# A two-layer transformer megakernel: the experts' weights are requested after the paged loop's last gathers instead of after those of its sixth group

## What was changed

SyncE waits for the semaphores `overlay2` and `overlay3` at 16 * 10 each, where it waited for `overlay1` at 16 * 10, before it requests the two parts of the weights. These are groups 2 and 6, and 3 and 7, counted from 0; before, it was groups 1 and 5. Nothing else is changed.

```diff
@@ -2351,7 +2351,8 @@
             sp.wait_ge(sem("lin_scaled"), 16)
             sp.wait_ge(sem("lin_mem"), 4)
-            sp.wait_ge(sem("overlay1"), 16 * 10)
+            sp.wait_ge(sem("overlay2"), 16 * 10)
+            sp.wait_ge(sem("overlay3"), 16 * 10)
             by_expert = wE_d.rearrange("(e p) f -> p e f", p=P)
             sp.dma_start(w_high, by_expert[:, LOW:NE + 1, :]).then_inc(sem("ld_wE"), 16)
             sp.dma_start(w_low, by_expert[:, 0:LOW, :]).then_inc(sem("ld_wE_low"), 16)
```

## What the kernel has to compute

```python
# paged attention: B, T, D = (16, 4, 256) by its setup; here 32 sequences of 32 tokens
k_blocks = k_blocks.at[blk, :, off, :].set(k.transpose(0, 2, 1, 3))
v_blocks = v_blocks.at[blk, :, off, :].set(v.transpose(0, 2, 1, 3))
k_all = k_blocks[block_tables].transpose(0, 2, 1, 3, 4).reshape(Bx, G, -1, HD)
v_all = v_blocks[block_tables].transpose(0, 2, 1, 3, 4).reshape(Bx, G, -1, HD)
scores = jnp.einsum('bghtd,bgsd->bghts', qg, k_all) * SCALE
allowed = (kpos <= pos) & (kpos > pos - WINDOW)
p = jax.nn.softmax(jnp.where(allowed, scores, -jnp.inf), axis=-1)
o = jnp.einsum('bghts,bgsd->bghtd', p, v_all)
return jnp.einsum('bto,do->btd', o, Wo)
...
# experts: h, i, E = (256, 128, 16)
logits = xt @ Wr.T + bias
probs = jax.nn.softmax(logits, axis=-1)
topk_val, topk_idx = jax.lax.top_k(probs, 2)
w = topk_val / (jnp.sum(topk_val, axis=-1, keepdims=True) + EPS)
y = jnp.einsum('tei,eih->teh', jax.nn.silu(g) * u, Wd)
routed = jnp.einsum('tke,tk,teh->th', oh, w, y)
shared = jax.nn.silu(xt @ sWg) * (xt @ sWu) @ sWd
return routed + shared
...
x = x + _L1_ffn_ref(_L1_cond2_ref(x, ...), ...)
```

## Baseline

| | |
|---|---|
| median of 3 runs | 537.75 us (534.52 to 540.5) |
| the profiled execution | 537.78 us, span 536.0 us |
| granted TensorE clock, mean | 0.957 |
| busy: PE, DVE, ACT, POOL | 86%, 66%, 49%, 47% |
| DMA bytes | 51.77 MB, mean 97 GB/s |

### One profiled run, no edit

The page is one execution under the profiler, slowest core; times in us unless marked ns, Lnnn a source line. Parts: engine busy times, 40 slices in busy tenths (PEclk is TensorE's granted clock), DMA queues, the critical chain, the costliest instruction groups (busy, mean ns, idle before and its releaser), DMA issues. The chain is left out here.

```text
span 536.0 us, 10774 instructions
## 1 busy us (share of the span) xinstructions
PE 463.3 (86%) x4139; PEld 354.8 (66%) x4139; DVE 354.9 (66%) x790; ACT 260.1 (49%) x580; POOL 253.3 (47%) x231
## 2 busy tenths in 40 slices
PE   2888879999899989999998779996798779499963
PEld 0576637888688768887786333485687666299952
DVE  2747647888668778787378755479688787434423
ACT  7247765344244243433467643257887664034530
POOL 5026553555345348776766400007777207336660
PEclk9989999999999999999999889897999999789995
DMA  4555638000000002221300000021116802598316
GB/s 161 208 171 216 268 148 263 0 1 1 1 0 1 1 20 65 64 70 50 130 4 2 2 1 1 1 78 30 38 30 216 319 3 103 171 335 277 119 62 235
DMA packets 23794, 51.77 MB, mean 97 GB/s; under 512 B 4232, under 2 KB 14625, under 8 KB 22592
## 3 DMA queue, kind: packets, MB, share of 16 engines
q1 hardware_dynamic: 17776, 40.88, 22.1%
q0 software_dynamic: 5968, 10.22, 6.3%
HBM read 44.25 MB, written 12.37 MB: 106 GB/s over the span
## 5 line engine op out<-in xcount | busy, mean ns | idle before, releaser
L754 PE MATMUL ps<-x_split,gate_up_split 128*128 128x512 f32 x384 | 96.4, 393 | 0.1
L754 PEld LDWEIGHTS ps<-x_split,gate_up_split 128*128 128x128 f32 x384 | 72.1, 188 | 17.1 <-issue 1.5
L2247 POOL DMA_INDIRECT wbig<-new_kv,prepi x40 | 44.2, 1104 | 66.1 <-DMA new_kv<-work 54.2
L948 POOL TENSOR_TENSOR gate_up_split<-wbig,gate_up_split 128x768 fp32r<-128x768 f32 (+1 forms) x24 | 41.5, 1731 | 52.3 <-ACT gate_up_split L886 52.2
L867 DVE TENSOR_TENSOR hidden_split<-work,hidden_split 128x512 fp32r<-128x512 f32 x32 | 36.3, 1135 | 21.7 <-ACT hidden_split L937 21.7
L776 PE MATMUL ps<-hidden_split,down_split 128*128 128x512 f32 x160 | 42.5, 395 | 2.6 <-issue 1.4
L2178 POOL DMA_INDIRECT chosen<-work,wbig x31 | 30.5, 984 | 29.6 <-issue 15.1
L937 ACT ACTIVATE hidden_split<-work 128x512 fp32r<-128x512 f32 x32 | 20.1, 629 | 47.3 <-DVE work L861 45.2
L954 POOL TENSOR_TENSOR down_split<-wbig,down_split 128x384 fp32r<-128x384 f32 (+1 forms) x24 | 29.1, 1213 | 25.9 <-ACT down_split L893 25.8
L2247 POOL DMA_INDIRECT wbig<-in_cache_dram,prepi x32 | 33.5, 1047 | 7.6 <-issue 7.1
L776 PEld LDWEIGHTS ps<-hidden_split,down_split 128*128 128x128 f32 x160 | 29.8, 188 | 10.6 <-issue 4.2
(11 more groups left out here) (354 smaller groups left out, 1157.8 us busy)
## 6 DMA issues: line engine op xcount, KB each, us to landing
work<-in_wE_dram SPq DMA_DIRECT2D x1, 5376.0 KB, 18.8
wbig<-in_wF_dram SPq DMA_DIRECT2D x3, 1664.0 KB, 6.9
sorted<-wmid SPq DMA_DIRECT2D x1, 3999.0 KB, 15.8
wbig<-in_wG_dram SPq DMA_DIRECT2D x1, 3072.0 KB, 10.4
wbig<-in_wE_dram SPq DMA_DIRECT2D x6, 384.0 KB, 3.8
wbig<-chosen SPq DMA_DIRECT2D x4, 512.0 KB, 5.3
wbig<-sorted SPq DMA_DIRECT2D x1, 1935.0 KB, 12.6
wmid<-in_wE_dram SPq DMA_DIRECT2D x5, 384.0 KB, 7.4
```

What stands on the lines that cost most here:

```text
L754: mm = nc.tensor.matmul(o, self.gus[:, w % 2, a, 2 * m + k, :], self.xs[:, b, k, n * HALF:(n + 1) * HALF], start=(k == 0 and a == b), stop ...
L948: nc.gpsimd.tensor_tensor(self.gus[:, k % 2, 1, 0:self.gu_chunks], self.gate_up[:, :, j * P:(j + 1) * P], self.gus[:, k % 2, 0, 0:self.gu_ ...
L2247: return nc.gpsimd.indirect_dma_start(dst, None, table, bass.IndirectOffsetOnAxis(ap=rows.bitcast(U32), axis=0), **({} if bound is None el ...
```

## Timing with the edit

The edit hardly moved the run time (-0.47%).

The kernel after the change takes 536.41 us (median of 22 executions), the kernel before 539.24 us (22 executions); the ratio is 0.9953, 95% interval 0.9933 to 0.9973. By the ratio that is 2.5 us less, and the interval allows for 1.5 to 3.6 us; it compares fast executions only, so it is not quite the quotient of the two medians, which lie 2.83 us apart. The profiled execution took 537.31 us, its span is 535.5 us, its mean granted TensorE clock 0.951.

What follows compares the result with a forecast made beforehand. The prediction held the kernel bound by the paged loop where the change acts; 537.75 us less the 1.8 us wait, with some tenths lost, gave 536.2 us, between 533.0 and 540.0 us.

Steps and rivals of the forecast that it cites:

- the lost tenths: Whole kernel: some tenths of the 1.8 us removed from the paged loop would not reach the end, giving 536.2 us.
- The landing without the load: Paged loop: undisturbed, a group's rows land 2.7 us after its last gather starts; the seventh group's at about 413.9 us.
- Nothing new waits: Experts' stage: weights requested by 420.5 us land at 439.3 and about 442.2 us, 14 to 16 us before first use.
- The strongest way to the other side: Route and first scatters delayed beside the load, or a lower clock in the experts' stage: time about 540.5 us.
- The term that was mis-sized: Paged loop: removing TensorE's wait for the seventh group's rows takes 1.8 us from the loop, most reaching the end.
- a lower clock as a danger of the change: Experts' stage: a lower granted clock might take more than was gained; with this or delayed scatters or route, about 540.5 us.

## Afterwards

### Why the prediction was right, and where its sum was short

The prediction gave 536.2 us, 1.8 us (less some tenths) under the 537.75 us known then, a ratio of 0.997; the kernel after measured 536.41 us against 539.24 us, a ratio of 0.9953 (0.9933 to 0.9973), or 2.5 us less. That the time came out within 0.2 us is in part luck: 537.75 us was the median of three executions and 1.49 us under the 539.24 us measured over 22, and the forecast gain, 1.55 us after the lost tenths, was 1.28 us less than the distance of the two medians; the two errors nearly cancel. The measured ratio is below the forecast one, which lies in its interval.

**The main cause.** The kernel is faster because TensorE no longer waits in the paged loop for the rows of the seventh of eight groups. Before, 6.5 MB of the experts' weights had been requested 4.5 us ahead of that group's last gather (406.7 and 411.20 us), kept the DMA engines at 378 to 415 GB/s from 410 us on, and the rows landed 5.8 us after their gather's start. TensorE had nothing to do for 1.81 us. With the weights requested behind the last gather this wait is 0, and the step from the sixth to the seventh group fell from 9.55 to 7.58 us.

**That it is this wait and the large load.** With only the large part of the weights (5376 KB) moved, the kernel took 535.34 us against 539.39 us and no transpose waited near the load. With only the small part (1152 KB) moved it took 539.22 us, and the wait was 2.35 us. With the load requested one group earlier it took 539.05 us, and the wait turned up one group earlier, 2.10 us, and only there. With the request behind the seventh group's rows it took 537.42 us, and the seventh group had no wait. Only for the large part alone is the gain clear in the ratio (0.9929, interval 0.9896 to 0.9963); the intervals of the other three all reach 1. To narrow this, 81 executions of these kernels and of the kernel before on that chip can be set side by side at the same mean granted clock: a line through time and clock, with one slope for all (3.3 us less for 0.01 more of clock) and one constant for each kernel, gives -1.9 us for the request behind the seventh group, -3.0 us for the large part alone, +0.1 us for the small part alone and +0.2 us for one group earlier, each within about 0.5 us (one standard error) and against the kernel before. By this line there is a gain only where the large load was requested after the seventh group's rows had landed. What a kernel gains or loses by its clock is left out of these differences. Why the large part alone gave 3.0 us and not 2 us, if that is more than scatter, was not settled.

**The landing without the load.** The prediction took 2.7 us from the last gather's start to landing. In the kernel after, the request waits for the last rows and went out 2.9 us after the start of the last gather (420.38 and 423.3 us). The step held. In the six profiles in which TensorE waited for rows beside the large load, these were there 5.6 to 6.6 us after the start of their group's last gather.

**Nothing new waits.** The prediction put the first use of the late weights 14 to 16 us behind their landing; in the kernel after, the large part landed at 440.9 us and was first read at 456.13 us, 15.2 us later. The small part is first read by the experts' tiles, and these waited some 6 us for the sorted rows in both kernels, not for weights.

**The loop's end and the scatter beside the load.** The strongest way to the other side was that the route and the scatters suffer from the load that now runs beside them. In the profiles of before and after they do not: from the eighth group's transpose to the start of the last scatter it was 34.96 us before and 35.02 us after. For the scatters this tests little, as the first one started at 441.49 us, when the large part had landed, and the DMA engines were down to a busy share of 0.31 from 442 us on. The issue of the scatters and their landing, first in the kernel before, then after:

```profile
L2169 POOL DMA_INDIRECT sorted<-work,prepi x16: 967/971/1057, 441.0 to 460.3; - x16
...
DMA to landing us min/median/max: 2.5/2.6/3.6
```

```profile
L2169 POOL DMA_INDIRECT sorted<-work,prepi x16: 970/974/1067, 441.5 to 460.8; - x16
...
DMA to landing us min/median/max: 2.5/2.7/3.2
```

**The term that was mis-sized.** The sum took 1.8 us for the wait, "with some tenths lost on the way". Nothing was lost: the step from the sixth to the seventh group shrank by 1.97 us. The sum also put at nothing what can follow the wait. In three of the five profiles in which TensorE waited more than 1 us for rows beside the load (2.03, 2.10 and 2.35 us), the granted clock fell to 0.50, 1.2 GHz, behind it, and the next group took 1.0 to 1.5 us more; in the other two (1.60 and 1.81 us) it stayed at 1.00. That the wait brings on the fall is likely, but not shown. Over three profiles of the kernel before, the stretch from the first to the eighth group's transpose took 52.31, 53.67 and 52.21 us, on average 52.73 us; in the one profile of the kernel after it took 50.32 us. This difference of 2.4 us is near the measured 2.5 us. But how often the clock falls behind the wait is not known from so few profiles, and the interval of the measured ratio does not exclude the plain 1.8 us. The mean granted clocks show no such second gain either: 0.951 over the kernel before and 0.951 and 0.953 over the kernels in which the large load was moved behind the seventh or the eighth group, but 0.954 and 0.953 over the two that kept the wait. What lies between 1.97 us and 2.5 us stays open.

The prediction had named a lower clock as a danger of the change, in the experts' stage. The traces do not settle that danger for the route: of three profiles with the large load beside it, two show the clock at 0.50 there and 2.4 to 2.6 us more to the last scatter, and of five with the large load earlier, two do (1.6 and 2.6 us more). Whatever it costs is contained in the 22 executions, and the kernel after is faster all the same.

The Trainium skill, page "DMA: Bandwidth & Descriptors", section "Queues, rings and completion order", says that each DMA engine goes round between the queues for which it has work, a packet at a time. The trace agrees so far as rows of the gathers, which go through another queue than the weights, did land in the middle of the load, at 5.7 us (median) and not at its end; which packets lay ahead of them no run here shows.

The Trainium skill, page "TensorE: Matmul & The Clock Gate", section "HAM oscillation — how this bites in real kernels", describes a wait for a DMA behind which TensorE goes on at the lower clock. The trace agrees in the three profiles named; behind the waits of 1.60 and 1.81 us the clock stayed at 1.00.

### What to carry to other kernels

A big prefetch is not free just because the DMA engines look idle: ask which small transfers on the critical path will land during it, and by how much their consumer is ahead of them. If the prefetch has slack (here the last of it landed at 428.4 us and the first use was at 455.6 us), request it behind the last of these small transfers. Look at the granted clock behind a wait of TensorE, since the wait may cost more than its length, and compare stretches between the same instructions when executions differ by more than the effect.

### What the runs showed of the hardware

Rows of an indirect gather landed 2.9 us (median) after issue on DMA engines that were otherwise nearly idle, in the kernel with the request behind the seventh group, and 5.7 us (median) beside a load at 380 to 400 GB/s, in the kernel with the request one group earlier; POOL issued its gathers no slower for it: from the 30th to the 39th start it took 12.42 us with the load beside most of it (403.99 to 416.41 us, the kernel before) and 12.43 us without it (406.52 to 418.95 us, the kernel after).

The granted clock can fall far from any change and cost as much as the change is worth. In the kernel with the request behind the seventh group it stood at 0.50 in the route, where it was 1.00 in the profiles of before and after:

```profile
439.49:441.19 1.70, 1.69 (x6) 1.60 (x7) 0.58 (x5) 0.00 (x0) 1.40 (x2) 0.50 0.38 131
441.19:443.19 2.00, 2.00 (x6) 1.55 (x6) 1.83 (x15) 0.00 (x0) 1.19 (x2) 0.50 0.20 68
```

From the eighth group to the last scatter this execution needed 37.44 us instead of 35.0 us. The same fall came in the kernels with only the small or only the large part moved (37.58 and 37.62 us) and, shorter, in one of three profiled executions of the kernel before (36.57 us), but not in the other two. So it comes with an early and with a late request; whether a late one makes it more frequent can't be told from eight profiles. What sets it off in one execution and not in another stays open.
